# Resident down weights, a last layer in blocks of two 64-slot parts, and a reordered prologue

### What is the reference?

```python
def bi_wkv(r, k, v, w, u, time_emb):
    tf = sigmoid(sum(time_emb, -1))[:, None, None]
    decay = exp(-exp(w))[None, :] * (0.5 + 0.5 * tf[:, :, 0])
    ek = exp(minimum(k, 30.0)); ekv = ek * v
    # a = a * decay + ekv_t ; b = b * decay + ek_t, forward and in reverse
    euk = exp(minimum(u + k, 30.0))
    num = nf + nb - ekv + euk * v
    den = df + db - ek + euk
    return sigmoid(r) * (num / maximum(den, 1e-8)) * (0.8 + 0.2 * tf)

# layer 0: 48 kept experts, top 8 per token, at most 96 tokens per expert, width 96
# layers 1, 2: 8 and 14 experts, top 2, width 176, and a shared expert of width 352
#   y = sum_e g_e * (silu(x @ wg_e) * (x @ wu_e)) @ wd_e + shared(x)
# layer 3: 16 experts, top 2, width 128, 4-bit weights
w_up, w_down = _dequant(q_up, ...), _dequant(q_down, ...)   # (q - 8) * block scale * global scale
a = square(maximum(einsum('th,ehi->tei', x, w_up), 0.0))
y = einsum('tei,eih->th', a * wdense[:, :, None], w_down)
```

### What was edited?

Down weights: those of layers 1 and 2 are loaded once per expert into `wD`, layer 1's at the start of `wR`, layer 2's over spent units of `R` (`at_R` says where a unit lies now). Layer 2's up weights all come after layer 1's last block. Layer 3: a block of 128 slots is two parts of 64, each of its own expert (`GS`, `NP`), which makes 24 blocks instead of 31; the weights of each part come from DRAM by a load of their own into one of 16 buffers (`w3r`), and TensorE reads no expert numbers there. Scans of layers 2 and 3: six units in each of layers 1 and 2, the last of each between shared products. Routing: one-hots are made before the first shared product, and the lists before the second shared up; in the prologue each scan goes ahead of the finish of the one before, and the one-hots of both halves come after the last of them.

```diff
+NP = [0, 1, 1, 2]
+GS = [0] + [P // k for k in NP[1:]]
-BK = [0] + [2 * TT + n - 1 for n in NE[1:]]
+BK = [0] + [-(-(2 * TOK // GS[l] + NE[l] - 1) // NP[l]) for l in range(1, NL)]
-XB, OB, WB = 6, 3, 4
+XB, OB, WB = 6, 3, 16
-QN = [0, 5, 7]
+QN = [0, 6, 6]
+DQ = [0, 10, 6]
 def unpacked(layer, b):
-    e = 2 * (b // 4) + b % 4 + 2 * QN[1] * (layer - 1)
-    return e if layer < 3 and b % 4 < 2 and b < 4 * QN[layer] and e < E3 else None
+    return DQ[layer - 1] + b // 2 if layer < 3 and b % 2 == 0 and 0 <= b < 2 * DQ[layer] else None
+        wD = [None, wR[0:IH, 0:E1 * 2 * C],
+              R[0:IH, 0:E2 * 2, :].rearrange("p a n -> p (a n)")]
+        w3r = wR[:, 0:WB * 2 * C].rearrange("p (w n) -> p w n", w=WB)
+            def load_down(layer, e0, e1):
+                r = row0(layer)
+                sp.dma_start(wD[layer][:, e0 * 2 * C:e1 * 2 * C].rearrange("p (a n) -> p a n", n=C),
+                             flat[r + e0 * I1:r + e1 * I1, DN0:DN0 + C].rearrange("(a i) n -> i a n", i=IH)
+                             ).then_inc(down_in[layer], 16)
+            def load_up2():
+                sp.wait_ge(bd_done, B0[2])
+                for q in range(2 * KT):
+                    load_up(2, q)
...
-            def load_block(layer, b):
...
+            def load_parts():
+                sp.wait_ge(be_ready, 3)
                 for s in range(2):
                     sp.wait_ge(w3_in[s], 16 * E3 // 2)
-                for e in range(0, E3, 4):
-                    sp.dma_start(w3r[:, e:e + 4, :], w3[e:e + 4, :, :].rearrange("e p n -> p e n")
-                                 ).then_inc(up_in, 16)
+                for t in range(NP[3] * BK[3]):
+                    w = t % WB
+                    if t >= WB:
+                        sp.wait_ge(bd_done, B0[3] + (t - WB) // NP[3] + 1)
+                    e = sp.value_load(be[0:1, t:t + 1], min_val=0, max_val=E3 - 1)
+                    sp.dma_start(w3r[:, w, :], w3[bass.ds(e, 1), :, :].rearrange("a p n -> p (a n)")
+                                 ).then_inc(w_in[w], 16)
...
             def block_up(layer, b, e):
...
-                        mm = pe.matmul(bank2(n)[:, 0:P], xT_s[:, s, kt, :], own[:, kt * P:(kt + 1) * P],
-                                       start=kt == 0, stop=kt == KT - 1, skip_group_check=True)
+                        for g in range(NP[3]):
+                            part = slice(g * GS[3], (g + 1) * GS[3])
+                            mm = pe.matmul(bank2(n)[part, 0:P], xT_s[:, s, kt, part],
+                                           w3r[:, (t + g) % WB, kt * P:(kt + 1) * P],
+                                           start=kt == 0, stop=kt == KT - 1, skip_group_check=True)
...
             def block_down(layer, b, e):
...
                 if layer < 3:
-                    pe.wait_ge(w_in[w], 16 * (n // WB + 1))
+                    own = wD[layer][:, bass.ds(e * 2 * C, 2 * C)]
                     for h in range(2):
-                        mm = pe.matmul(dst, hT_s[0:IH, s, h, :], wr[0:IH, w, h * C:(h + 1) * C], start=h == 0,
-                                       stop=h == 1, skip_group_check=True)
+                        mm = pe.matmul(dst, hT_s[0:IH, s, h, :], own[:, h * C:(h + 1) * C], start=h == 0, stop=h == 1,
+                                       skip_group_check=True)
                 else:
-                    own = w3r[:, bass.ds(e, 1), :].rearrange("p a n -> p (a n)")
-                    mm = pe.matmul(dst, hT_s[:, s, 0, :], own[:, C:2 * C], start=True, stop=True,
-                                   skip_group_check=True)
+                    for g in range(NP[3]):
+                        part = slice(g * GS[3], (g + 1) * GS[3])
+                        mm = pe.matmul(dst[part, :], hT_s[:, s, 0, part], w3r[:, (NP[3] * b + g) % WB, C:2 * C],
+                                       start=True, stop=True, skip_group_check=True)
...
             scans0(4)
+            scans0(5)
             route_choose(0)
             finish0(4)
-            scans0(5)
             route_gates(0)
+            scans0(6)
             finish0(5)
-            scans0(6)
-            route_slots(0)
+            scans0(7)
             finish0(6)
-            scans0(7)
             finish0(7)
             cond(0, 1)
+            route_slots(0)
+            route_places(0)
             route_choose(1)
+            route_values(0)
+            route_slots(1)
             route_gates(1)
-            route_slots(1)
+            route_values(1)
+            route_places(1)
             read_lists()
...
                 slots(layer)
+                slot_tables(layer)
                 if shared:
                     shared_product(layer, 0)
-                slot_tables(layer)
-                if shared:
-                    shared_product(layer, 1)
                 read_lists2(layer)
                 block_experts(layer)
                 if shared:
+                    shared_product(layer, 1)
                     shared_product(layer, 2)
...
                 if shared:
+                    q = Q0[layer] + QN[layer] - 1
                     for k in range(SHEAD, NSH):
                         shared_product(layer, k)
+                        for ph in range(2 * (k - SHEAD), min(2 * (k - SHEAD) + 2, 4)):
+                            wkv_part(q, ph)
```

More of the change, by code:

```diff
@@ L50 @@
 NSH, SHEAD = 6, 3
-XB, OB, WB = 6, 3, 4
[L54 to L59, removed]
-QN = [0, 5, 7]
+XB, OB, WB = 6, 3, 16
+RW = 2 * KT * E2 * I2
+UP1 = RW - 2 * KT * E1 * I1
+assert E1 * 2 * C <= UP1 and WB * 2 * C <= RW
+BM, GM = max(BK), max(k * n for k, n in zip(NP, BK))
+RL = [0, UNITS, 2 * UNITS, E2 * 2]
+assert RL[3] >= 3 * UNITS
+Q0 = [0, UNITS + NGR, UNITS + NGR + 6]
+QN = [0, 6, 6]
+DQ = [0, 10, 6]
+assert Q0[2] + QN[2] == NL * UNITS and 4 * (QN[1] - 1) <= BK[1] and 4 * (QN[2] - 1) <= BK[2]
+assert sum(DQ) == E3 and 2 * DQ[1] <= BK[1] and 2 * DQ[2] <= BK[2]
 SHQ = [0]
+NDE = UNITS
 for _l, _n in ((1, E1 * I1), (2, E2 * I2)):
     SHQ.append(SHQ[-1] + (_n + SH1 - 1) // P - _n // P + 1 + len(SHW))
-assert Q0[2] + QN[2] == NL * UNITS and 4 * QN[1] <= BK[1] and 4 * QN[2] <= BK[2]
 MAGIC = 12582912.0
@@ L194, in sbt @@
                 return tables.enter_context(nc.sbuf_tensor(name, shape, dt))
-            less = sbt("less", [P, BK[3], E3])
+            less = sbt("less", [P, GM, E3])
             A2 = sbt("A2", [P, 2 * TT, P], BF16)
-            O2 = sbt("O2", [P, 2 * TT, BK[3]], BF16)
-            B2 = sbt("B2", [P, 2, 2 * TT, BK[3]], BF16)
+            O2 = sbt("O2", [P, 2 * TT, BM], BF16)
+            B2 = sbt("B2", [P, 2, 2 * TT, BM], BF16)
             lg = sbt("lg", [P, TT, 3 * E3])
@@ L387, in load_late_up, with load_up @@
-            def load_late_up():
-                sp.wait_ge(bu_done, B0[1] + BK[1])
+            def load_up(layer, q):
+                n, first = NE[layer] * I1 // P, sum(CH[:layer])
+                sp.dma_start(wU[layer][:, q, 0:n * P].rearrange("p (c n) -> p c n", n=P),
+                             wglu[first:first + n, :, q * P:(q + 1) * P].rearrange("c p n -> p c n")
+                             ).then_inc(up_in, 16)
+            def load_down(layer, e0, e1):
[3 more added lines that the diff above has]
+                             ).then_inc(down_in[layer], 16)
@@ L389, in load_late_up @@
+            def load_up2():
+                sp.wait_ge(bd_done, B0[2])
                 for q in range(2 * KT):
-                    load_up(2, q, EARLY, RC // P)
-                sp.dma_start(wR[:, :, RC // P * P:RC], up_of(CH[0] + CH[1] + RC // P, 0, RC % P)
+                    load_up(2, q)
+                n = E2 * I2 // P
+                sp.dma_start(wU[2][:, :, n * P:E2 * I2], up_of(sum(CH[:2]) + n, 0, E2 * I2 % P)
                              ).then_inc(up_in, 16)
-            def load_block(layer, b):
[L395 to L401, removed]
@@ L442, in _ @@
                 if layer < 3:
[L443 to L448, removed]
+                    sp.wait_ge(c_ready, 4 * layer + 4)
+                    load_down(2, *((0, NDE), (NDE, E2))[layer - 1])
+                    for e in range(DQ[layer - 1], DQ[layer - 1] + DQ[layer]):
                         store_w3(e)
@@ L451, in _ @@
                             load_q(e + 2)
-                    load_block(layer, b)
-                    if layer == 1 and b - WB in (2, 6, 10, 14):
-                        load_up(2, (b - WB) // 4, 0, EARLY)
+                else:
+                    load_parts()
                 for w in range(OB):
@@ L462, in _ @@
                     load_shared(2)
-                    load_late_up()
-                if layer == 2:
-                    load_w3()
+                    load_up2()
             for n, (hf, m) in enumerate(BLOCKS):
@@ L512, in wkv_sums @@
                 add(num, ident_s, dif[:, buf, 0, :], True, False)
-                add(den, ident_s, unit(R, q), False, False)
+                add(den, ident_s, unit(R, at_R(q)), False, False)
                 pe.wait_ge(scan_ready, o + 1)
```

(52 more changed lines are left out.)

61 lines of the change are left out of this document (31 added, 30 removed).

### What does the profiler show before the change?

One profiled execution on the slowest core, in us unless ns is written; L12 is line 12 of the kernel. 1 busy time (PEld: TensorE's weight loads), 2 busy tenths in 40 slices (PEclk: granted clock), 3 DMA queues, 4 the chain that ended last, 5 costly groups with the idle time before them and its releaser, 6 DMA issues.

```text
span 680.5 us, 9217 instructions
## 1 busy us (share of the span) xinstructions
PE 519.8 (76%) x2773; PEld 361.6 (53%) x2773; DVE 406.2 (60%) x786; ACT 224.8 (33%) x595; POOL 312.0 (46%) x276
## 2 busy tenths in 40 slices
PE   2765541799999998988778989889789926587655
PEld 1453331678788776455554663556554724355435
DVE  6977876499999995587660256777562382011001
ACT  2320040322222224166442240665342313544330
POOL 4554001799999710336552003467552004666550
PEclk9966755899999996999997969999899955878787
DMA  8200000588845303358994472576444712222324
GB/s 232 62 32 0 0 32 9 145 227 216 242 127 153 93 0 103 102 178 276 281 274 146 159 220 62 178 236 188 119 144 158 263 62 62 86 86 93 86 89 167
DMA packets 86650, 91.65 MB, mean 135 GB/s; under 512 B 8460, under 2 KB 69644, under 8 KB 86604
## 3 DMA queue, kind: packets, MB, share of 16 engines
q1 hardware_dynamic: 76908, 64.58, 31.7%
q0 software_dynamic: 9696, 26.49, 13.1%
HBM read 70.73 MB, written 20.32 MB: 134 GB/s over the span
## 4 chain that ended last, share of the span: by engine, by line
PE 60%; DVE 16%; issue 9%; DMA 5%; SPq 4%; ACT 2%; another core or an unknown queue 2%; POOL 1%; DVEq 0%; POOLq 0%; ACTq 0%
PE y_ps L616 9%; PE g_ps L742 5%; PE u_ps L589 4%; PE u_ps L709 4%; PE r_ps L693 4%; PE y_ps L764 4%; PE g_ps L709 3%; PE u_ps L662 3%; PE g_ps L746 3%; PE y_ps L680 3%; PE g_ps L671 3%; PE y_ps L508 2%; PE g_ps L604 2%; DVE fwd L1080 2%
## 5 line engine op out<-in xcount | busy, mean ns | idle before, releaser
L1644 POOL DMA_INDIRECT xs<-ctab,idx_g x83 | 81.9, 987 | 151.9 <-DVE idx_g L1306 126.7
L1651 POOL DMA_INDIRECT ybuf<-o_s,idx_s x83 | 84.7, 1021 | 94.3 <-ACT o_s L930 80.4
L1612 POOL DMA_INDIRECT xg<-ctab,idx x36 | 56.1, 1560 | 54.2 <-DVE idx L1433 46.6
L616 PE MATMUL y_ps<-P,o_hi 128*128 128x512 f32 x144 | 59.8, 415 | 0.2 <-DVE o_lo L1454 0.2
L693 PE MATMUL r_ps<-ident_s,xs 128*128 128x128 f32 x166 | 37.0, 308 | 28.6 <-issue 16.3
L742 PE MATMUL g_ps<-wr,hT_s 88*128 88x256 f32 x208 | 54.8, 386 | 3.7 <-DMA wr<-in_wglu 2.6
L1330 DVE TENSOR_TENSOR h_s<-a_s 128x128 f32<-128x128 f32 x31 | 9.1, 292 | 80.5 <-ACT a_s L916 50.0
L616 PE MATMUL y_ps<-P,o_lo 128*128 128x512 f32 x144 | 56.5, 393 | 0.0
L930 ACT ACTIVATE o_s<-g_ps 128x256 f32<-128x256 f32 x83 | 31.8, 383 | 52.3 <-PE g_ps L742 26.4
L693 PEld LDWEIGHTS r_ps<-ident_s,xs 128*128 128x128 f32 x166 | 21.7, 154 | 50.7 <-issue 40.2
L908 ACT ACTIVATE xT_s<-r_ps 128x256 f32<-128x256 f32 x83 | 31.2, 376 | 39.1 <-PE r_ps L693 29.3
(11 more groups left out here) (252 smaller groups left out, 1149.8 us busy)
## 6 DMA issues: line engine op xcount, KB each, us to landing
wup<-in_wglu SPq DMA_DIRECT2D x36, 256.0 KB
wr<-in_wglu SPq DMA_DIRECT2D x52, 176.0 KB
ysb<-ybuf SPq DMA_DIRECT2D x6, 1024.0 KB, 6.9
wR<-in_wglu SPq DMA_DIRECT2D x8, 704.0 KB
wdn<-in_wglu SPq DMA_DIRECT2D x12, 384.0 KB
raw_q<-in_wq SPq DMA_DIRECT2D x16, 256.0 KB
w<-w3o SPq DMA_DIRECT2D x16, 256.0 KB
wR<-w SPq DMA_DIRECT2D x4, 1024.0 KB
```

The source lines that it names most:

```text
L616: mm = pe.matmul(y_ps[:, m, hf, :], o[:, b, m * P:(m + 1) * P], P1[:, b, hf * HALF:(hf + 1) * HALF], start=first and n == 0, stop=last and ...
L1612: pool.indirect_dma_start(out=xg[:, j % XG, :], out_offset=None, in_=ctab, in_offset=bass.IndirectOffsetOnAxis(ap=idx[:, j:j + 1], axis=0) ...
L1644: pool.indirect_dma_start(out=xs[:, n % XB, :], out_offset=None, in_=ctab, in_offset=bass.IndirectOffsetOnAxis(ap=idx_g[:, b:b + 1], axis= ...
L1651: pool.indirect_dma_start(out=ybuf, out_offset=bass.IndirectOffsetOnAxis(ap=idx_s[:, b:b + 1], axis=0), in_=o_s[:, n % OB, :], in_offset=N ...
```

### How long did it take before?

| what | value |
|---|---|
| time, median of 3 runs | 683.53 us (682.3 to 685.4) |
| profiled execution | 682.27 us, span 680.5 us |
| TensorE matmul busy | 519.8 us, 76% |
| VectorE / ScalarE / GpSimd busy | 406.2 / 224.8 / 312.0 us |
| DMA | 91.65 MB, mean 135 GB/s; hardware queue 64.58 MB, GpSimd's queue 26.49 MB |
| DMA rate in 40 slices of the span | 281 GB/s in the highest |
| chain that ended last | TensorE 60%, VectorE 16%, issue 9%, DMA 5% |

### What did the forecast say?

Four serial stages plus a prologue were priced separately, TensorE fullest in the expert blocks but idle behind loads. Gains of 12 + 7 + 17 + 12 = 48 us from 683.5 gave 635.5, stated as 637, 8 in 10 between 620 and 657.

### What happened to the run time?

Faster: a run takes 4.6% less time than it did.

The changed kernel takes 655.1 us (median of 10 runs, 646.6 to 662.3) against 683.4 us (10 runs): 0.954 of the time before, 95% interval 0.950 to 0.959, so some 31 us less. The ratio is that of fast runs alone, so it isn't 655.1 over 683.4. The profiled execution took 650.6 us, a little less than the median.

| step begins | before, us | after, us | gained up to here |
|---|---|---|---|
| first gather of layer 0 | 115.8 | 103.6 | 12.3 |
| layer 1's conditioning product | 254.4 | 243.1 | 11.3 |
| layer 1's first block | 288.4 | 276.0 | 12.4 |
| layer 1's shared tail | 367.3 | 349.1 | 18.3 |
| layer 2's conditioning product | 393.5 | 373.1 | 20.4 |

What follows compares the result with a forecast made beforehand.

Steps and rivals of the forecast that it cites:

- The prologue (12 us forecast): In the prologue, scans ahead of finishes and moved one-hots fill most of VectorE's waits and two like waits: 12 us.
- Layers 1 and 2 (12 and 7 us forecast): Blocks no longer wait for a load inside: layer 1 from 79 to 67 us, layer 2 from 92 to 85.
- Lists ahead of the shared products (3 us forecast): In layers 1 and 2, tables and lists ahead of the shared products give back some 3 us before the first gathers.
- scans in the tails (3 us back): The last scan unit between the shared products of layers 1 and 2 costs about 3 us.
- Layer 3 (17 us forecast): Layer 3: 31 to 24 blocks at 2.97 us each give 21 us; 17 counted, with added loads and waiting first parts.
- The way it could have ended slower: Layer 3's part loads get only the mean of 134 GB/s, kernel about 701 us; chance of slower 0.04.

### Why was the prediction right in its range and too large in its sum?

The forecast was 637 us, between 620 and 657; measured are 655.1, a gain of some 31 us where 48 were summed. That is 2 us inside the range: its width held the result, as three of the four terms came out too large and none clearly too small. Main cause of the gain: the prologue's order and the seven blocks that layer 3 saves. With the prologue's order alone put back the kernel took 671.4 us, 15 us more; with one part of 128 slots per block, so 31 blocks again in layer 3, it took 668.2 us, 15 us more; with the down weights loaded per block again 659.6, 4 us more. By themselves these are good to about 5 us each; they add up to 35.

**The prologue (12 us forecast): right.** VectorE waited there 17.3 us for sums, logits and lists; with scans ahead of finishes and the one-hots of both halves at the end it waits 3.6. The first gather starts 12.3 us sooner and layer 1 11.3 us. The run with the old order has every one of the waits back, to the tenth of a us.

**Layers 1 and 2 (12 and 7 us forecast): the step that failed.** The forecast took the loads of layer 1's and 2's down weights, one per block, and of an early part of layer 2's up weights for what kept TensorE idle, and TensorE's busy time, 63 of 79 us in layer 1, for what could be reached. Measured: 78.9 to 73.1 us and 91.8 to 89.7, 8 us in place of 19; in two other executions with the same code there the stretches were 74.3 and 74.5, 93.0 and 93.1 us, so layer 2's part may be nothing. The trace of before already had it: in the blocks of layer 1 TensorE waits for a load of down weights once, in those of layer 2 never. From its waits in layer 1: us, times, longest.

```profile
PE r_ps L727 <- issue: 9.7, 8, 2.3
...
PE g_ps L742 <- DMA wr<-in_wglu: 2.6, 1, 2.6
```

TensorE's busy time didn't change (63 to 64 and 79 to 78 us); most of the idle time did not go with the loads. In layer 1 of the changed kernel blocks start 2.6 and mostly 3.5 to 4.0 us apart in turn, and TensorE waits up to 0.8 us in the longer ones. Leaving out ScalarE's scaling of layer 3's weights took this pattern away, but four blocks of 4.9 to 6.1 us came in its place, with 10.7 us of ScalarE's waits for something that the profile puts on no engine of this core, and the kernel took 660.3 us. Leaving out VectorE's unpacking as well, or VectorE's scans (65 us of work), shortened neither stretch beyond what executions differ by either. Leaving out the traffic of those weights, where their arithmetic was left out already, brought layer 1 from 75.4 to 68.3 us and layer 2 from 90.9 to 88.6. That points to transfers that no block waits for as a part of layer 1's shortfall: with the down weights resident the stretch still moved 177 GB/s, and without layer 3's weights 74. It is not shown: either is one execution, the two times, 658.0 and 649.0 us, are of two chips and differ by 6 us, good to about 6, each against its own runs of the kernel before, and the kernel without the traffic is by its ratio no quicker than the changed one (0.954 both). What keeps TensorE idle for 10 of layer 2's 89 us stays open; a candidate that was not isolated is ScalarE's waits without a source, 4.0 us in the changed kernel's blocks of layer 2.

**Lists ahead of the shared products (3 us forecast), and scans in the tails (3 us back): both nothing.** In layer 2 the gather indices are there 21.2 us after conditioning instead of 23.6, but the first block starts 33.5 us after it, before 32.3: it stands behind the third shared product, which VectorE makes late, after 5.6 us of idle time. The scan unit between shared products is free: layer 2's tail takes 24.0 us in both traces, 22.6 of them TensorE's.

**Layer 3 (17 us forecast): right in its cause, too large by 7.** Two parts do cost about one block at the full clock, but not at the half. From the chain of waits of after, two consecutive blocks at full clock and two at half, and under them the stretches that these lie in (the granted clock is the third number from the right, before DMA share and GB/s):

```profile
561.98 0.59 PE u_ps L733 x8
...
564.25 0.59 PE g_ps L733 x8
...
576.71 1.05 PE u_ps L733 x8
...
579.85 1.05 PE g_ps L733 x8
```

```profile
561.40:568.00 6.60, 4.85 (x42) 2.52 (x40) 0.58 (x2) 4.06 (x15) 3.82 (x5) 1.00 0.91 276
569.00:581.50 12.50, 9.71 (x48) 4.74 (x49) 1.06 (x4) 5.69 (x20) 7.07 (x8) 0.50 0.84 272
```

These blocks take 2.27 us at 2.4 GHz and 3.14 at 1.2. The same up step in the kernel before, with half as many instructions and all 128 columns, from its chain of waits, two blocks at full clock and two at half, and the stretch of the latter:

```profile
580.56 0.52 PE g_ps L716 x4
...
582.98 0.53 PE u_ps L716 x4
...
595.43 0.85 PE g_ps L716 x4
...
597.82 0.85 PE u_ps L716 x4
```

```profile
594.70:600.20 5.50, 5.43 (x21) 4.66 (x22) 0.74 (x3) 3.28 (x11) 3.77 (x4) 0.50 0.22 73
```

At full clock 0.53 became 0.59, and a block there took 2.42 us. At half clock 0.85 became 1.05, and a block that took 2.39 us takes 3.14, in rows between which TensorE doesn't wait. The Trainium skill, TensorEngine Tiling (Array Packing), section Theoretical Speedup, states up to twice the speed for a dimension of at most 64. These rows agree: four half-wide matmuls take 1.11 times as long as two full ones at full clock, and 1.24 times at half.

What was mis-sized is the price of a block, 2.97 us: from the first block to the last landing it was 2.95 us before (91.4 over 31) and is 3.31 after (79.4 over 24). A two-part block takes 0.75 us more at half clock, and the clock of the stretch fell from 0.78 to 0.72. At 0.72 some 0.56 of the 79.4 us run at half clock, at most 14 blocks of 3.14 us, so the first of these costs at most some 10 us, an estimate from these rows; no run separates the two. And the head grew from 27.9 to 29.9 us, as TensorE waits for the first part loads. The timeline of after, with the idle time before each:

```profile
550.24 1.12 PE L733 MATMUL u_ps<-wR,xT_s 128*64 128x128 f32 x8 [3.08 <-DMA wR<-w]
...
553.16 1.12 PE L733 MATMUL g_ps<-wR,xT_s 128*64 128x128 f32 x8 [1.18 <-DMA wR<-w]
```

With the first 16 loads ahead of the expert list the head was 26.7 us, but the blocks then took 81.7 us at a clock of 0.69: the head is a real wait, and filling it didn't shorten the stage by more than 0.9 us. The Trainium skill, TensorE: Matmul & The Clock Gate, section HAM oscillation — how this bites in real kernels, tells of pieces of work, each shorter than the DMA wait behind it, that start at the half clock over and over. The 0.50 and 1.00 above come in turn likewise, but TensorE is busy for 59.8 of the 79.4 us here, and not all of its waits are for loads. In a later stretch of after at full clock three blocks, from 582.50 to 591.62 us, took 3.0 us each, as ScalarE waited for something that the profile puts on no engine of this core; the stretch behind them, 592.0 to 598.5 us, is at half clock again (0.50):

```profile
584.94 0.28 ACT L934 ACTIVATE a_s<-u_ps 128x128 f32<-128x128 f32 x1 [2.01 <-remote]
...
590.62 0.28 ACT L934 ACTIVATE a_s<-u_ps 128x128 f32<-128x128 f32 x1 [2.47 <-remote]
```

```profile
582.00:591.80 9.80, 6.16 (x53) 3.31 (x53) 0.88 (x3) 3.56 (x12) 6.09 (x7) 1.00 0.91 296
```

Such waits add up to 15.0 us in layer 3 of after, and to 20.7 in that of before. What in this kernel holds the clock down there was not isolated.

**The way it could have ended slower**, part loads at the mean of 134 GB/s and a time of 701 us, did not come: the stretch moved 223 GB/s, and 272 to 296 in the three pieces above. TensorE waited for part loads 4.5 us in all, in the first three blocks.

### What carries over to other kernels?

An engine's idle time in a stage is not a price for the one wait that the change removes: here the loads, the scaling or the scans were taken away in turn, and the stretch stayed within a few us, with other waits in it. Where an in-order engine waits for one engine's result and other work can be put there, the wait can be worth nearly its full length: in the prologue 13.7 us of waits less brought the first gather 12.3 us forward. Price a block of a new shape at both clocks that its stage is granted, and look whether the new shape leaves the stage's clock as it was.

### What was not expected of the hardware?

- Layer 3 runs at half and at full clock in turn; a block in which TensorE hardly waits costs 3.14 or 2.27 us by that. 24 blocks of 2.27 us would take 54 us, not 79; an estimate, and a lower bound, as three blocks at full clock took 3.0 us each behind waits of ScalarE.
- Two half-wide parts cost no more than one whole block at full clock (2.27 against 2.42 us), but 3.14 against 2.39 at half.
- Taking 65 us of work from VectorE changed the two stretches by 1.1 us each, one shorter and one longer. With 8 us less of ScalarE's work in layer 1, 10.7 us of its waits without a source stood there; whether the one brought the other is open.
- Transfers that no block waits for may still cost: layer 1 was 7.1 us shorter in the one execution in which the weights of layer 3 no longer moved under it.
